# Keys turned in the banks of the scores, and output projections issued as two half sums

**Profiler page.** The page is one execution under the profiler, slowest core; times in us unless marked ns, Lnnn a source line. Parts: engine busy times, 40 slices in busy tenths (PEclk is TensorE's granted clock), DMA queues, the critical chain, the costliest instruction groups (busy, mean ns, idle before and its releaser), DMA issues. The chain is left out here.

```text
span 1728.8 us, 28639 instructions
## 1 busy us (share of the span) xinstructions
PE 1534.0 (89%) x11533; PEld 1306.1 (76%) x11536; DVE 973.3 (56%) x1998; ACT 600.6 (35%) x1424; POOL 564.6 (33%) x458
## 2 busy tenths in 40 slices
PE   4899999999999879987799999999999999999826
PEld 4788887888787668865688888888888788888723
DVE  6656666566655646648555444544544454455487
ACT  3212222122221224422353443435344343534345
POOL 3535444353433325522222221312222131222045
PEclk9999999999999989998899999999999999999958
DMA  5101111011110012201110010101001010100021
GB/s 163 48 27 50 35 40 37 25 58 30 38 38 25 1 55 73 69 1 57 54 38 25 25 38 1 57 6 38 26 25 38 11 52 2 38 26 1 1 73 49
DMA packets 81229, 64.43 MB, mean 37 GB/s; under 512 B 7280, under 2 KB 66928, under 8 KB 81104
## 3 DMA queue, kind: packets, MB, share of 16 engines
q1 hardware_dynamic: 80240, 62.47, 12.4%
q10 hardware_dynamic: 864, 0.20, 0.1%
HBM read 60.56 MB, written 2.10 MB: 36 GB/s over the span
## 5 line engine op out<-in xcount | busy, mean ns | idle before, releaser
L956 POOL TENSOR_TENSOR att_probs<-att_probs,att_total 128x512 f32<-128x512 f32 x64 | 82.9, 1295 | 566.6 <-DVE att_total L748 428.8
L142 POOL TENSOR_TENSOR att_w_lo<-att_w_raw,att_w_hi 128x512 fp32r<-128x512 f32 x160 | 205.5, 1309 | 160.2 <-ACT att_w_hi L137 160.2
L70 PE MATMUL att_proj<-att_w_hi,kv_hi 128*128 128x256 f32 x768 | 223.9, 291 | 8.7 <-PEq L223 8.6
L70 PE MATMUL att_proj<-att_w_hi,att_o_hi 128*128 128x512 f32 x512 | 205.2, 401 | 24.2 <-issue 24.2
L70 PE MATMUL att_proj<-att_w_hi,kv_lo 128*128 128x256 f32 x768 | 218.9, 285 | 0.0
L70 PE MATMUL att_proj<-att_w_lo,kv_hi 128*128 128x256 f32 x768 | 218.8, 285 | 0.0
L70 PE MATMUL att_proj<-kv_hi,att_w_hi 128*128 128x512 f32 x512 | 217.3, 424 | 0.0
L764 DVE TENSOR_TENSOR x_rows<-att_proj,x_rows 128x512 f32<-128x512 f32 x128 | 88.6, 692 | 220.4 <-PE att_proj L70 220.4
L70 PE MATMUL att_proj<-kv_hi,att_w_lo 128*128 128x512 f32 x512 | 206.9, 404 | 0.0
L70 PE MATMUL att_proj<-kv_lo,att_w_hi 128*128 128x512 f32 x512 | 206.8, 404 | 0.0
L70 PE MATMUL att_proj<-att_w_hi,att_o_lo 128*128 128x512 f32 x512 | 201.0, 392 | 0.0
(11 more groups left out here) (153 smaller groups left out, 2950.8 us busy)
## 6 DMA issues: line engine op xcount, KB each, us to landing
att_w_raw<-in_wq SPq DMA_DIRECT2D x64, 256.0 KB, 2.9
att_w_raw<-in_wo SPq DMA_DIRECT2D x64, 256.0 KB, 2.7
ln_stage<-in_ctx_t SPq DMA_DIRECT2D x8, 512.0 KB, 5.0
att_w_raw<-in_wk SPq DMA_DIRECT2D x16, 256.0 KB, 3.5
att_w_raw<-in_wv SPq DMA_DIRECT2D x16, 256.0 KB, 3.4
ffn_w_raw<-in_gate_t SPq DMA_DIRECT2D x10, 256.0 KB, 2.9
ffn_w_raw<-in_up_t SPq DMA_DIRECT2D x10, 256.0 KB, 3.2
ffn_w_raw<-in_down_t SPq DMA_DIRECT2D x10, 256.0 KB, 3.0
```

The lines of the kernel that those rows point to most:

```text
L70: last = eng.matmul(out, a, b, start=(first and n == 0), stop=(n == 3 * len(terms) - 1))
L142: eng.tensor_tensor(self.lo[:, chunk], self.raw[:, n % RAW_SLOTS], raw(self.hi[:, chunk]), ALU.subtract)\
L956: eng.tensor_tensor(probs[:, u % 2, 0:n], probs[:, u % 2, 0:n], total[:, u % 2, 0:n].unsqueeze(2).broadcast_to([P, n, KL]), ALU.mult)\
```

**Timings so far.**

| what | value |
|---|---|
| median of the runs | 1729.88 us |
| the profiled execution: its own time | 1730.62 us |
| its span in the profile | 1728.8 us |
| TensorE busy, in matmuls | 1534.0 us (89%) |
| VectorE busy | 973.3 us (56%) |
| ScalarE busy | 600.6 us (35%) |
| GpSimd busy | 564.6 us (33%) |
| TensorE busy of 200 us, 200 to 400 (first attention) | 192.99 us, granted clock 1.00 |
| TensorE busy of 300 us, 900 to 1200 (second attention) | 279.93 us, granted clock 0.95 |

**Computes.**

```python
x = x + L0_xattn(layernorm(x), ctx, mask)   # rotary positions, 64 keys for each batch
x = x + L0_ffn(layernorm(x))
x = x + L1_xattn(layernorm(x), ctx)         # rms norm of q and k, keys of ctx and x: 128 for each batch
x = x + L1_ffn(x)
# attention: q = x @ wq, k = kv @ wk, v = kv @ wv
# out = softmax(q k^T * scale (+ mask)) v ; result = out @ wo, the sum over 32 heads
```

**Modification.** The keys are turned into the banks of the scores, with semaphores of their own (`keys_full`, `keys_copied`), and leave the numbering of the `att` banks. An output projection is issued as two halves (p = 0: the heads of the older unit of the pair; p = 1: those of the younger), which sum into the same bank; each half waits only for its own unit. The first halves of the first two tiles go ahead of both second halves. At a layer's end the first halves of the last four tiles stand ahead of the last unit's turned probabilities.

```diff
-def split_product(eng, out, terms, more=False, first=True):
+def split_product(eng, out, terms, first=True, last=True):
...
-            last = eng.matmul(out, a, b, start=(first and n == 0), stop=(n == 3 * len(terms) - 1))
+            ins = eng.matmul(out, a, b, start=(first and n == 0), stop=(last and n == 3 * len(terms) - 1))
...
+        def key_unit(g, h):
+            return 4 * g + 2 * h
+
+        def key_bank(g, h, i):
+            return sco[(SJ * key_unit(g, h) + i) % 2]
...
             def turn_keys(g, h):
+                need(eng, sco_drained, SJ * key_unit(g, h))
                 for i in range(TKH):
...
-                    turned, out = att_room("key", g, h, i)
-                    need(eng, turned_copied, turned)
-                    need(eng, out_drained, out)
-                    bank = att_bank("key", g, h, i)
+                    bank = key_bank(g, h, i)
                     for c in range(4):
                         last = eng.transpose(bank[:, c * P:(c + 1) * P], k_rows[:, 4 * i + c], st.ident[:])
-                    last.then_inc(att_full, 1)
+                    last.then_inc(keys_full, 1)
 
             def scores(u):
...
-                eng.wait_ge(turned_copied, turned_by["key", g, h, TKH - 1] + 1)
+                eng.wait_ge(keys_copied, TKH * (2 * g + h + 1))
...
-            def project(g, h, t):
+            def project(g, h, t, p):
                 job = proj_job["out", g, h, t]
-                eng.wait_ge(w_split, weights.ready(g, C_O + GROUP - 1))
-                eng.wait_ge(out_drained, 2 * (4 * g + 2 * h + 2))
-                need(eng, proj_drained, job - 3)
-                split_product(eng, proj[job % 4][:], [
+                eng.wait_ge(w_split, weights.ready(g, C_O + 2 * p + 1))
+                eng.wait_ge(out_drained, 2 * (4 * g + 2 * h + p + 1))
+                if p == 0:
+                    need(eng, proj_drained, job - 3)
+                last = split_product(eng, proj[job % 4][:], [
                     (o_hi[:, a, 2 * t:2 * t + 2, :], o_lo[:, a, 2 * t:2 * t + 2, :], w_hi[:, C_O + a], w_lo[:, C_O + a])
-                    for a in range(GROUP)]).then_inc(proj_full, 1)
+                    for a in (2 * p, 2 * p + 1)], first=(p == 0), last=(p == 1))
+                if p == 1:
+                    last.then_inc(proj_full, 1)
+
+            def fill_first(work):
+                if work[0][0] == "kv":
+                    kv_job(*work[0][1:])
+                    return
+                project(*work[0][1:], 0)
+                project(*work[1][1:], 0)
+                project(*work[0][1:], 1)
+
+            def fill_rest(work):
+                for i, what in enumerate(work[1:]):
+                    if what[0] == "kv":
+                        kv_job(*what[1:])
+                        continue
+                    if i:
+                        project(*what[1:], 0)
+                    project(*what[1:], 1)
...
             for u in range(UNITS - 2):
+                scores(u)
                 work = filling(*divmod(u, 4))
-                scores(u)
-                fill(work[0])
+                fill_first(work)
                 q_sums(u + 1)
-                for what in work[1:]:
-                    fill(what)
+                fill_rest(work)
...
             scores(u + 1)
             turn(u)
-            project(g, 0, 3)
+            for p in range(2):
+                project(g, 0, 3, p)
             weigh(u)
+            for t in range(4):
+                project(g, 1, t, 0)
             turn(u + 1)
             weigh(u + 1)
             for t in range(4):
-                project(g, 1, t)
+                project(g, 1, t, 1)
...
             def copy_keys(g, h):
                 for i in range(TKH):
-                    eng.wait_ge(att_full, att_job["key", g, h, i] + 1)
+                    eng.wait_ge(keys_full, TKH * (2 * g + h) + i + 1)
                     part = slice((TKH * h + i) * BANK, (TKH * h + i + 1) * BANK)
-                    eng.activation(k_cols[:, part], att_bank("key", g, h, i)[:], ACT.Copy,
-                                   scale=1.0 if rope else st.qk_norm[:, 0:1]).then_inc(turned_copied, 1)
+                    eng.activation(k_cols[:, part], key_bank(g, h, i)[:], ACT.Copy,
+                                   scale=1.0 if rope else st.qk_norm[:, 0:1]).then_inc(keys_copied, 1)
```

More of the change, by code:

```diff
@@ L69, in split_product @@
         for a, b in ((lhs_hi, rhs_hi), (lhs_lo, rhs_hi), (lhs_hi, rhs_lo)):
-            last = eng.matmul(out, a, b, start=(first and n == 0), stop=(n == 3 * len(terms) - 1))
+            ins = eng.matmul(out, a, b, start=(first and n == 0), stop=(last and n == 3 * len(terms) - 1))
             n += 1
-    return last
+    return ins
 def raw(ap):
@@ L378, in attention @@
     number("q", 1, 1)
-    for i in range(TKH):
-        number_att("key", 0, 0, i)
     for u in range(UNITS):
@@ L388, in attention @@
             number("q", u + 2, 0), number("q", u + 2, 1)
-        new_keys = (g, 1) if n == 1 else (g + 1, 0) if n == 3 and g + 1 < NKV else None
         for i in range(TJ):
             number_att("turn", u, i)
-        if rope and new_keys:
-            number_att("key", *new_keys, 0)
         for i in range(2):
             number_att("out", u, i)
-        if not rope and new_keys:
-            for i in range(TKH):
-                number_att("key", *new_keys, i)
     for t in range(4):
@@ L441, in attention @@
         out_rounded, out_drained = sem("out_rounded"), sem("out_drained")
+        keys_full, keys_copied = sem("keys_full"), sem("keys_copied")
         inverted, normed, v_copied = sem("inverted"), sem("normed"), sem("v_copied")
@@ L597, in weigh @@
                     last.then_inc(att_full, 1)
-            def project(g, h, t):
+            def project(g, h, t, p):
                 job = proj_job["out", g, h, t]
-                eng.wait_ge(w_split, weights.ready(g, C_O + GROUP - 1))
-                eng.wait_ge(out_drained, 2 * (4 * g + 2 * h + 2))
-                need(eng, proj_drained, job - 3)
-                split_product(eng, proj[job % 4][:], [
-                    (o_hi[:, a, 2 * t:2 * t + 2, :], o_lo[:, a, 2 * t:2 * t + 2, :], w_hi[:, C_O + a], w_lo[:, C_O + a])
-                    for a in range(GROUP)]).then_inc(proj_full, 1)
-            def fill(what):
-                kv_job(*what[1:]) if what[0] == "kv" else project(*what[1:])
+                eng.wait_ge(w_split, weights.ready(g, C_O + 2 * p + 1))
[3 more added lines that the diff above has]
+                last = split_product(eng, proj[job % 4][:], [
+                    (o_hi[:, a, 2 * t:2 * t + 2, :], o_lo[:, a, 2 * t:2 * t + 2, :], w_hi[:, C_O + a], w_lo[:, C_O + a])
+                    for a in (2 * p, 2 * p + 1)], first=(p == 0), last=(p == 1))
[16 more added lines that the diff above has]
+                    project(*what[1:], 1)
             for j in range(KVH):
@@ L641, in _ @@
             scores(u)
-            project(g, 0, 0)
+            work = filling(g, 2)
+            fill_first(work)
             q_sums(u + 1)
-            project(g, 0, 1)
-            project(g, 0, 2)
+            fill_rest(work[:3])
             scores(u + 1)
             turn(u)
-            project(g, 0, 3)
+            for p in range(2):
+                project(g, 0, 3, p)
             weigh(u)
+            for t in range(4):
+                project(g, 1, t, 0)
             turn(u + 1)
```

**Effect.** Faster: a run takes 5.4% less time than it did.

| | before | after |
|---|---|---|
| median of four runs | 1729.74 us | 1635.76 us |
| lowest to highest | 1728.78 to 1732.37 us | 1635.21 to 1637.03 us |
| the profiled execution: its own time, its span | 1730.62 us, 1728.8 us | 1635.48 us, 1633.6 us |
| TensorE busy, in matmuls | 1534.0 us (89%) | 1508.0 us (92%) |

The ratio is 0.9455, with a 95% interval of 0.9439 to 0.9472: 94 us less.

A forecast was written before the change was run, and what follows sets the result against it. TensorE was taken to bound both attention layers. 1730 - 48 (second-layer gaps) - 22 (clock) - 21 (first-layer waits) - 3 (layer ends) = 1636 us, with 2 us for new waits 1638 us; range 1624 to 1668 us.

The forecast's parts named there:

- TensorE bounds both attentions: Both attention layers: TensorE is busy in 279.7 of 300 us; the change is worth its idle time and slow stretches removed.
- The gaps ahead of the turned keys: Second layer: turning the keys waits for VectorE to drain their banks, 15 times; removing this saves 48 us.
- A slow stretch behind each gap: Second layer: TensorE runs slower behind each gap; without gaps full clock is expected, 22 us more.
- the price of 1.5 us for each gap: Second layer: granted clock of 0.97, a loss of 9 us over 300 with six gaps, some 1.5 us each.
- The scores would not wait for the keys' copies: Second layer: ScalarE copies the keys while the next query projection runs, so the scores should not wait.
- the rival, slower by them: Second layer: key copies hold back the next scores over 5 us in 15 cases, clock still dipping; about 1740 us; slower 0.03.
- The first layer's wait for the unit just weighed: First layer: output projection waits for VectorE's drain, 17 times, 24.2 us; with the older pair first some 21 us go.
- the softmax chain moves along with TensorE: First layer: the softmax chain is released by the third projection and so moves with TensorE; no size given.
- The four early half sums at each layer's end: Ends of both layers: the early half sums save some 3 us in all.
- 2 us for small new waits: Whole kernel: no work is added; 2 us allowed for small new waits, taking 1636 us to 1638 us.
- their three terms: Both attentions: 48 us for gaps and 22 us for clock in the second layer, 21 us for waits in the first.

**Why the prediction was right, and where a term of it was off.**

The prediction was 1638 us, in 1624 to 1668; the kernel took 1635.76 us, 94 us less than before (ratio 0.9455, 0.9439 to 0.9472). The main cause is the second attention's turn of the keys: in banks of its own it no longer waits for VectorE to drain the weighed values. With that part alone the kernel took 1660.8 us, 69 of the 94 us.

- *TensorE bounds both attentions, so its idle time and its slow stretches are the whole gain.* Borne out: after the change it is busy in 299.6 of 300 us there (279.7 before), and the two attentions shrank by 93.9 us of the span's 95.2.
- *The gaps ahead of the turned keys are worth 48 us.* They were worth some 50 us: the second attention lost 72.8 us when the keys alone were moved, of which some 22.4 us were the clock (next step). The idle time of the rows, 3.28 us in most units, leaves a little out: from the start of the weighing to the start of the next query projection a unit went from 6.20 to 2.79 us, 3.41 us less.
- *A slow stretch behind each gap is worth 22 us more in all.* The sum came out, measured by itself: with 12 matmuls of no use put into each gap, so that the keys were turned no earlier but TensorE was not idle, the second attention shrank by 21.5 us and the whole kernel by 18.5 us, and the granted clock rose from 0.95 and 0.97 to 1.00. In the first gap the added matmuls held up the keys by 0.9 us, so the slow stretches cost some 22.4 us. The Trainium skill, page "TensorE: Matmul & The Clock Gate", section "What's actually happening", has the throttled clock as the default state, which activity releases; that matmuls in the gap keep the clock up agrees with it. But the price of 1.5 us for each gap was wrong as a mechanism: of fourteen gaps of 3.3 to 3.5 us in the kernel before, four brought no slow stretch and ten brought one of 1.6 to 2.6 us. The price came from one row with a granted clock of 0.97; the 300 us before it had 0.95, which by the same working (15 us, six gaps) gives 2.5 us for each and 37.5 us in all. That the row chosen gave the right sum is partly luck.
- *The scores would not wait for the keys' copies, and the rival, slower by them, would not come about.* Right: ScalarE ended the copies 1.9 us before the scores began. The drain ran a little earlier than forecast, beside the end of the query projection and the first 0.3 us of the scores; it was over ahead of the output projection, and nothing waited for it.
- *The first layer's wait for the unit just weighed is worth 21 us, and the softmax chain moves along with TensorE.* It was 21.2 us with the whole change, and 21.1 us when only the output projections were split, which shortened the second attention by nothing. TensorE is busy in 399.8 of 400 us there, so no chain took the wait's place.
- *The four early half sums at each layer's end save some 3 us.* This step was wrong. With the last four tiles summed behind the last weighing instead, the kernel took 1635.1 us, no more than with the early sums. They were placed into the wait for the last unit's probabilities (5.2 us in the second layer, 4.0 in the first), but they themselves wait for the drain of the unit just weighed, and their second halves for the last drain: 9.2 us of new idle time stand against 9.2 us less ahead of the probabilities. In the second layer they also run at half clock. The waits for the last drain in the kernel before (2.0 and 1.5 us) went without the early sums as well, since the half sums of the older unit stand before it. The time of an end as a whole shows nothing of this size: from the last scores of the first layer to its next stage it was 33.5 us before, 30.6 with the whole change and 30.9 without the early sums, but 33.5 again when only the output projections were split, early sums and all. The granted clock there lay between 0.78 and 0.89 in the kernels measured.
- *2 us for small new waits.* No new wait showed inside the attentions. Between them, from the start of the first layer's next stage to the first scores of the second attention, the time went from 237.5 to 240.0 us, but TensorE's busy time in the same 981 matmuls rose by as much (206.0 to 208.5 us), so this is clock and not a wait. With the gaps filled, a change that does not touch that part, it was 238.9 us.

The sum held to 2 us in part by luck: the two attentions gave 93.9 us where their three terms made 91, and the 3 us for the ends, which did not come as described, were nearly cancelled by the 2 us allowed for waits. All that lies outside the two attentions gave 1.3 us.

**What to carry to other kernels.**

Where a bank's two uses tie an engine that bounds the stage to another engine's drain, look for a bank whose last reader is long done: here the gap cost 3.4 us nearly each time, and the clock of TensorE behind it 1.5 us more on average. Count both. Price the second over the whole stage, not from one stretch: behind equal gaps it was nothing or up to 2.6 us. To tell the two apart, fill the gap with work of no use and measure. Work moved forward into a wait must be free of that wait's own cause: half sums of the older unit are, those that need the unit just weighed are not.

**What the runs showed of the hardware.**

- Gaps of 3.3 to 3.5 us, between some 2 us of short matmuls (weighing) and 1 us more (the turned keys), brought TensorE to half clock behind ten of fourteen. The slow stretch began with the turn itself in four cases (eight transposes took 1.94 us in place of 1.23) and later in the others, once about 1.5 us behind the gap's end: from 1300 to 1302 us the granted clock was 0.51, and 512-column matmuls started 0.41 to 0.43 us apart (1.2 of 2.4 GHz), against 0.23 us otherwise. The gaps of 1.38 us in the first attention brought none (granted clock 1.00 from 100 to 500 us). The Trainium skill, page "TensorE: Matmul & The Clock Gate", section "Wait — 56ns, not 53.3ns?", gives 426.7 ns at 512 columns for the slow state, which agrees, and 215.7 ns for the fast one, where this trace has some 227 ns.
- The price of a slow stretch depends on what stands in it. At the second layer's end a gap of 5.20 us was followed by turned probabilities and weighing that took 1.97 and 2.96 us in place of 1.04 and 1.95, and then full clock: 1.9 us. One of 3.53 us was followed by fourteen matmuls of 512 columns at 0.43 us from start to start in place of 0.23: 2.8 us.
